# The loads of x in the loop issued by ScalarE on its own DMA queue

**Profiler page.** One profiled execution on the slowest core, in us unless ns is written; L12 is line 12 of the kernel. 1 busy time (PEld: TensorE's weight loads), 2 busy tenths in 40 slices (PEclk: granted clock), 3 DMA queues, 4 the chain that ended last, 5 costly groups with the idle time before them and its releaser, 6 DMA issues.

```text
span 1402.8 us, 25665 instructions
## 1 busy us (share of the span) xinstructions
PE 1398.2 (100%) x6151; PEld 1154.0 (82%) x6151; DVE 1221.6 (87%) x1415; ACT 1062.7 (76%) x1547; POOL 533.0 (38%) x999
## 2 busy tenths in 40 slices
PE   9999999999999999999999999999999999999998
PEld 6888888888888888888888888888888888888887
DVE  8988888898888988888888888898888988888885
ACT  7777777777777777777777777777777777777777
POOL 3642433424334244343442433424334244343430
PEclk9999999999999999999999999999999999999999
DMA  9999999999999999999999999999999999999996
GB/s 381 419 423 423 423 423 423 413 412 407 416 405 403 414 407 414 407 407 411 408 413 411 405 412 408 409 414 403 415 408 406 418 404 415 410 402 419 403 410 273
DMA packets 121835, 571.43 MB, mean 407 GB/s; under 512 B 13664, under 2 KB 13920, under 8 KB 89440
## 3 DMA queue, kind: packets, MB, share of 16 engines
q1 hardware_dynamic: 121824, 571.30, 100.6%
HBM read 302.81 MB, written 268.44 MB: 407 GB/s over the span
## 4 chain that ended last, share of the span: by engine, by line
PE 99%; ACT 0%; DMA 0%; issue 0%; ACTq 0%
PE h_psum L381 16%; PE h_psum L382 16%; PE h_psum L383 16%; PE y_psum L442 16%; PE y_psum L443 16%; PE y_psum L444 16%; ACT y_out L497 0%; PE h_psum L390 0%; DMA lead_head<-lead_first 0%; PE h_psum L408 0%; PE y_psum L420 0%; PE h_psum L409 0%; PE h_psum L401 0%; PE y_psum L424 0%; PE y_psum L428 0%
## 5 line engine op out<-in xcount | busy, mean ns | idle before, releaser
L497 ACT ACTIVATE y_out<-y_psum,norm_now 128x512 f32<-128x512 f32 x1024 | 712.6, 788 | 0.0
L309 DVE TENSOR_TENSOR x_lo<-x_raw,x_hi 128x1024 fp32r<-128x1024 f32 x508 | 622.6, 1226 | 17.5
L474 ACT ACTIVATE h_hi<-h_psum,norm_now 128x512 fp32r<-128x512 f32 x254 | 198.2, 780 | 329.7 <-PE h_psum L383 325.6
L443 PE MATMUL y_psum<-h_lo,w_hi 128*128 128x512 f32 x1020 | 396.7, 389 | 0.0
L444 PE MATMUL y_psum<-h_hi,w_lo 128*128 128x512 f32 x1020 | 396.7, 389 | 0.0
L442 PE MATMUL y_psum<-h_hi,w_hi 128*128 128x512 f32 x1020 | 396.7, 389 | 0.0
L381 PE MATMUL h_psum<-x_hi,w_hi 128*128 128x512 f32 x1016 | 395.2, 389 | 0.0
L382 PE MATMUL h_psum<-x_lo,w_hi 128*128 128x512 f32 x1016 | 395.2, 389 | 0.0
L383 PE MATMUL h_psum<-x_hi,w_lo 128*128 128x512 f32 x1016 | 395.2, 389 | 0.0
L314 DVE CAST x_hi<-x_raw 128x1024 fp32r<-128x1024 f32 x506 | 347.6, 687 | 2.0 <-DMA x_raw<-x 2.0
L230 POOL TENSOR_TENSOR norm_now<-par_now,rinv 128x5 f32<-128x5 f32 x62 | 36.2, 585 | 731.5 <-ACT y_out L497 731.4
(11 more groups left out here) (63 smaller groups left out, 396.0 us busy)
## 6 DMA issues: line engine op xcount, KB each, us to landing
out<-y_out SPq DMA_DIRECT2D x508, 512.0 KB, 8.6
x_raw<-x SPq DMA_DIRECT2D x253, 1024.0 KB, 11.2
w_raw<-weights SPq DMA_DIRECT2D x63, 512.0 KB, 11.1
lead_raw<-lead SPq DMA_DIRECT2D x8, 256.0 KB, 4.8
out<-y_out SPq DMA_DIRECT2D x7, 256.0 KB, 2.1
x_raw<-lead_x SPq DMA_DIRECT2D x2, 512.0 KB, 6.5
par<-params SPq DMA_DIRECT2D x1, 775.0 KB, 14.7
lead_head<-lead_first SPq DMA_DIRECT2D x1, 512.0 KB, 3.7
```

What stands on the lines that cost most here:

```text
L309: dve.tensor_tensor(x_lo[:, slot, cols], x_raw[:, slot, cols], x_hi[:, slot, cols].bitcast(F32), ALU.subtract).then_inc(x_split, 1)
L443: pe.matmul(acc, wh, hl[:, cols], start=False, stop=False)
L474: act.activation(to[:, slot, :], h_psum[:, slot, :], ACT_FN.Relu, **norm(0, w_slot)).then_inc(h_done, parts)
L497: act.activation(y_out[:, slot, chunk(j)][:, cols], y_bank(j, n)[:, cols], ACT_FN.Sigmoid, **norm(1 + j, w_slot)).then_inc(y_done, 1)
```

**Timings so far.**

| what | value |
| --- | --- |
| time, median of 3 runs | 1404.83 us (1404.72 to 1404.94) |
| time of the profiled execution | 1404.58 us |
| its span | 1402.8 us |
| TensorE (PE) busy | 1398.2 us, 100% of the span |
| VectorE (DVE) busy | 1221.6 us, 87% |
| ScalarE (ACT) busy | 1062.7 us, 76% |
| GpSimd (POOL) busy | 533.0 us, 38% |
| DMA | 571.43 MB, mean 407 GB/s, packets' time 100.6% of 16 engines' span |
| stores of 512 KB, issue to landing | 508, median 8.6 us |
| loads of x of 1024 KB, issue to landing | 253, median 11.2 us |
| chain that ended last | PE 99% |

**Task.**

```python
# x: (2048, 512, 64); DIM = 512, C = 64, INTER = 128; all float32
h = einsum('bdc,cid->bci', x, W1) + b1
h = (h - m1) * (g1 * rsqrt(v1 + EPS)) + be1
h = relu(h)
y = einsum('bci,cdi->bcd', h, W2) + b2
y = (y - m2) * (g2 * rsqrt(v2 + EPS)) + be2
out = sigmoid(transpose(y, (0, 2, 1)))
```

**Patch.** The load of unit k + 6 leaves the program of SyncE, where it stood at the head of step k. It now stands at the end of step k in ScalarE's program, behind the four sigmoids of unit k, with the same wait for the slot, and goes to ScalarE's own DMA queue. The loads ahead of the loop (units 0 to 5), the weights and the stores stay with SyncE.

```diff
@@ SyncE
             def body(g, first=False, last=False):
                 for k in range(U_BODY):
 
-                    if not (last and k + LOAD_LEAD >= U_BODY):
-                        unit = U_BODY * g + k + LOAD_LEAD
-                        sp.wait_ge(x_split, HALVES * (unit - X_SLOTS - 1))
-                        load_x(unit, (k + LOAD_LEAD) % X_SLOTS)
-
                     if k % Q == 0 and not last:
                         slot = k // Q
                         if not (first and k == 0):
@@ ScalarE
                     finish_y(U_BODY * g + k, k, stored, last and k == U_BODY - 1)
+                    if not (last and k + LOAD_LEAD >= U_BODY):
+                        unit, slot = U_BODY * g + k + LOAD_LEAD, (k + LOAD_LEAD) % X_SLOTS
+                        act.wait_ge(x_split, HALVES * (unit - X_SLOTS - 1))
+                        act.dma_start(x_raw[:, slot, :], x[unit, :, :]).then_inc(x_loaded[slot], DMA)
```

**Predicted.** The prediction took TensorE to bound the loop, with the DMA about 3% behind. It summed 0 us removed and 0 added, at most 1 or 2 us at the start, to 1405.0 us, range 1402.5 to 1414.

**After the run.** Slower: a run takes 0.66% more time than it did.

| kernel | median | single runs |
| --- | --- | --- |
| before | 1404.8 us | 1404.45 to 1405.61 us (15) |
| changed | 1415.82 us | 1404.74 to 1423.92 us (15) |

The ratio is 1.0066 (95% interval 1.0049 to 1.0084): slower by about 0.7%, and by an amount that differs from run to run. Some executions are as short as before, others 19 us longer. That scatter is part of the result. The profiled execution of the changed kernel took 1412.43 us, with a span of 1410.6 us.

The account below looks back on a forecast made before the run.

Parts of the forecast that it names:

- the two queues share the engines about evenly: Load and store queues on the DMA: 1 MB at half of 421 GB/s was to take 5.0 us.
- the stores get slower, but harmlessly, as their buffer comes round only after four units, 21.7 us: Stores on SyncE's queue: slower landing, but their buffer is reused only after four units, 21.7 us; 0 us added.
- the loads would land in 6 to 9 us: Loads of x, no longer behind the stores: estimated 6 to 9 us to landing, with 11.5 us left before the split.
- the issue moves 4.5 us back, behind the sigmoids: Load of unit k + 6: issue moves from 702.49 to 707.0, the end of unit k's sigmoids, 4.5 us later.
- ScalarE's issue costs nothing: ScalarE issues in its 1.3 us gap ahead of the next relu, against 0.64 us on SyncE; nothing moves on TensorE's path.
- the strongest way to slower is a DMA that moves less with two queues: Mixed reads and writes fall below 409 GB/s; at 400 GB/s the kernel takes about 1430 us; slower overall had chance 0.21.

**Why the prediction of no change was wrong.**

The forecast was 1405.0 us, in a range of 1402.5 to 1414; the kernel took 1415.8 us, 1.0066 times the time before.

**The main cause.** On ScalarE's queue the 8 KB packets of a load take about two thirds of the DMA from the 4 KB packets of the stores, and the load goes out 0.1 us ahead of its unit's first store. Two or three loads, its unit's own and the next ones, land ahead of the second store. In an undisturbed execution that store lands after 13 to 19 us, where it took 9.4 us in the median before. Its slot of the output buffer is wanted again by the unit four later, after 18.8 us. When the store is later than that, ScalarE waits. Waits up to 2.9 us were harmless; the longest in the changed kernel was 5.1 us, and a wait of 4.21 us held TensorE for 1.17 us. During such a wait neither loads nor stores are issued, and the DMA, which has some 2% of room by the packets' times, fell to 309 GB/s in the 4 us after that wait. In the profiled run of 1412.4 us these stalls took 7.2 us of TensorE's time between 420 and 700 us, of 7.8 us lost in all. What was changed, and what it gave, beside 1414.1 us when the changed kernel was measured a second time:

- 4 KB instead of 8 KB packets for the loads, each load still one, with x laid out in memory for it: 1404.98 us.
- The load on the same queue 2.6 us earlier against the stores, ahead of the sigmoids: 1405.55 us; behind the wait for the store, but still early: 1405.75 us.
- The load in its late place on the one queue of SyncE: 1404.72 us.
- Nearly all weights left out, so that the DMA moved 385 GB/s and the stores' queue carried little else: 1405.20 us.

With any one of these four changed, the loss was gone: the second queue, the packet size, the place and the traffic each bear on it. Late stores alone are not enough. With 4 KB packets and each load cut in two by columns the second stores still landed in 18.6 us, ScalarE waited for 105 stores, none longer than 2.9 us, and the kernel took 1405.25 us. So smaller packets took the loss away in both forms, but they brought the stores forward only when the load stayed whole.

**That the two queues share the engines about evenly.** This did not hold. In an undisturbed stretch of the changed kernel the packet records show 10 to 11 engines under load packets and 5 to 6 under store packets in the middle of a load, 68% and 30 to 33% by the queues' shares. That is the ratio of the two packets' times, 309 to 159 ns, and fits queues that take turns packet by packet. The Trainium skill, "DMA: Bandwidth & Descriptors", section "Queues, rings and completion order", states that each engine goes round robin between its rings and switches at packet boundaries. The shares in the trace agree. With whole loads in packets of 4 KB the shares were nearer to even, loads went from 8.0 to 9.1 us and stores from 13.4 to 8.8 us. With loads cut in two in packets of 4 KB the stores stayed at 16.3 us, which this rule alone does not explain.

**That the stores get slower, but harmlessly, as their buffer comes round only after four units, 21.7 us.** This is the step that failed: the delay of the stores was put at 0 us in the sum. The landing of a store was never sized, and the bound was 3 us too wide: the time counts from the sigmoids, and the second store is issued 3.0 us behind them, which leaves 18.8 us. The store's median went from 8.6 to 13.4 us, and its maximum in the profiled run is 21.7 us. ScalarE waited for 27 stores, 50.1 us in all, and the kernel took 11 us more in the median.

**That the loads would land in 6 to 9 us.** Right, though it was worked out from an even share: 8.0 us, and VectorE waited for none (2.0 us before).

**That the issue moves 4.5 us back, behind the sigmoids.** It moved 3.2 us. It came 1.7 us before the sigmoids of its unit (702.49 against 704.20) and now comes 1.5 us after their start (902.53 against 901.01), ahead of the fourth sigmoid. So the issue does not wait for the fourth sigmoid to start, though it stands behind it in the program.

**That ScalarE's issue costs nothing.** Right as to the cost: it takes 0.34 to 0.38 us, and the four sigmoids around it take 2.78 us, as before. It does not fall in the gap of 1.3 us ahead of the next relu, as the prediction had it, but among the sigmoids. Left out was the reverse: an issuer that stops for a store stops the loads too.

**That the strongest way to slower is a DMA that moves less with two queues.** This is not what happened. The undisturbed profile of the changed kernel moves 407 GB/s over the span, as before. The rate fell only behind stalls. The Trainium skill, same page, section "Rules for kernel authors", says that spreading DMAs over the issuing engines doesn't help the bandwidth, as all run on the same 16 engines. That agrees with the 407 GB/s, but the time was decided by who waits, not by the sum.

**Open.** Whether ScalarE's wait for the store must hold back the next load for the loss to arise: an attempt to undo it also set the load 2.2 us ahead of the stores (1407.3 us, no scatter). Open too is what tips one execution into the stalls and not another; the same kernel took 1405.2 and 1421.3 us. No trace was taken of an execution above 1413 us. A granted clock of 0.996 over 1421 us is worth about 5.7 us at most, an estimate, so the clock may add to the longest times; but executions of 1419.2 and 1421.3 us had 1.0, so the loss does not need it.

**What to carry to other kernels.**

Here a second DMA queue added no bandwidth (407 GB/s with one and with two); it changed who waits. On a DMA that is nearly full, ask for the traffic left behind: how long until its buffer is reused, counted from its own issue, and how many transfers of the other queue can pass it in that time, weighted by packet size. If a second queue is wanted, issue the prefetch clear of the burst of stores, try packets of one size on both queues, and see that the issuer doesn't stand behind the slow traffic's waits; and time it in many runs, since such a kernel may look unharmed in one: 6 of 27 executions of this one took under 1406 us.

**What was unexpected of the hardware.**

- Two loads of 64 partitions each, in place of one of 128, with the same 8 KB packets and nearly the same bytes, brought the DMA from the 405 and 407 GB/s of the two profiles of the changed kernel down to 330, and the kernel from 1414 to 1737 us. The mean load packet took 0.39 us instead of 0.33, and the mean 4 KB packet 0.20 instead of 0.16. Two loads cut by columns, each over all 128 partitions, did no such harm (1405.25 us). The Trainium skill, "DMA: Bandwidth & Descriptors", section "Rules for kernel authors", advises one transfer of 128 partitions in place of two over disjoint halves; the runs agree, and give the price here.
- A store's landing can grow from 8.6 to 16.3 us in the median, with 105 waits for it, without any change of the time that can be measured (1405.25 us).
